# Final normalisation with statistics and results of its own, first tile's statistics on VectorE; router's picks joined, row one-hots in two halves

**Profiler page.** One profiled execution on the slowest core, in us unless ns is written; L12 is line 12 of the kernel. 1 busy time (PEld: TensorE's weight loads), 2 busy tenths in 40 slices (PEclk: granted clock), 3 DMA queues, 4 the chain that ended last, 5 costly groups with the idle time before them and its releaser, 6 DMA issues.

```text
span 1764.8 us, 26581 instructions
## 1 busy us (share of the span) xinstructions
PE 1681.1 (95%) x9268; PEld 869.1 (49%) x9268; DVE 969.7 (55%) x1910; ACT 538.5 (31%) x721; POOL 464.4 (26%) x424
## 2 busy tenths in 40 slices
PE   8999999999999999999999999999999899999970
PEld 4454444444455544455555554444445555555530
DVE  6666877866567743478784554434334433333326
ACT  4442332334346520133331234311111122222215
POOL 2211111148854457600000000013322122212213
PEclk9999999999999999999999999999999999999995
DMA  6210110144301024411123676745656587589336
GB/s 245 76 48 25 48 48 25 48 142 145 108 25 48 24 96 145 125 30 43 69 78 121 213 253 252 258 171 196 213 215 251 201 292 218 160 267 307 81 56 238
DMA packets 72353, 247.34 MB, mean 140 GB/s; under 512 B 11969, under 2 KB 12225, under 8 KB 72257
## 3 DMA queue, kind: packets, MB, share of 16 engines
q1 hardware_dynamic: 47920, 173.77, 27.7%
q0 software_dynamic: 24336, 72.29, 14.3%
HBM read 166.03 MB, written 79.99 MB: 139 GB/s over the span
## 4 chain that ended last, share of the span: by engine, by line
PE 83%; POOL 5%; DVE 4%; DMA 3%; issue 2%; ACT 1%; SPq 0%; DVEq 0%; ACTq 0%; POOLq 0%
PE ps L828 15%; PE ps L829 15%; PE ps L830 15%; PE ps L1085 5%; POOL bucket_rows L631 4%; PE ps L838 3%; PE ps L1237 3%; PE ps L1238 2%; PE ps L1239 2%; PE ps L1173 2%; PE ps L1174 2%; PE ps L1064 2%; PE ps L1069 2%; PE ps L1251 2%; PE ps L1253 2%; PE ps L1252 2%
## 5 line engine op out<-in xcount | busy, mean ns | idle before, releaser
L828 PE MATMUL ps<-wslot,act_hi 128*128 128x512 f16 x1280 | 485.5, 379 | 2.5 <-DVE wslot L1578 1.5
L829 PE MATMUL ps<-wslot,act_hi 128*128 128x512 f16 x1280 | 485.4, 379 | 0.0
L830 PE MATMUL ps<-wslot,act_lo 128*128 128x512 f16 x1280 | 485.3, 379 | 0.0
L830 PEld LDWEIGHTS ps<-wslot,act_lo 128*128 128x128 f16 (+1 forms) x1280 | 125.3, 98 | 151.3 <-issue 0.3
L828 PEld LDWEIGHTS ps<-wslot,act_hi 128*128 128x128 f16 (+1 forms) x1280 | 125.4, 98 | 141.9 <-issue 1.8
L829 PEld LDWEIGHTS ps<-wslot,act_hi 128*128 128x128 f16 (+1 forms) x1280 | 125.3, 98 | 139.2 <-issue 0.5
L631 POOL DMA_INDIRECT bucket_rows<-pay,idx x157 | 174.6, 1112 | 46.8 <-issue 46.0
L624 POOL TENSOR_TENSOR nrm<-ssq,half_pow 128x8 f32<-128x8 f32 x40 | 77.1, 1928 | 236.2 <-DVE ssq L1826 235.9
L795 POOL DMA_INDIRECT sums<-yo,sum_i x27 | 42.9, 1589 | 257.6 <-DVE yo L2204 238.7
L1578 DVE SCALAR_TENSOR_TENSOR wslot<-stage,wslot 128x1024 f16<-128x1024 f32 (+1 forms) x72 | 84.9, 1220 | 11.8 <-ACT wslot L1299 11.7
L1299 ACT ACTIVATE wslot<-stage 128x1024 f32 (+1 forms) x72 | 72.0, 1045 | 52.2 <-PE ps L830 33.0
(11 more groups left out here) (331 smaller groups left out, 2817.3 us busy)
## 6 DMA issues: line engine op xcount, KB each, us to landing
stage<-in_weights SPq DMA_DIRECT2D x72, 512.0 KB, 4.3
expert_slots<-expert_w SPq DMA_DIRECT2D x8, 4096.0 KB, 19.1
z_prep_in<-in_weights SPq DMA_DIRECT2D x20, 512.0 KB, 5.6
expert_w<-z_prep_out SPq DMA_DIRECT2D x20, 512.0 KB, 3.0
f_prep_in<-in_weights SPq DMA_DIRECT2D x18, 512.0 KB, 9.7
expert_w<-f_prep_out SPq DMA_DIRECT2D x18, 512.0 KB, 5.2
agg_prep_in<-in_weights SPq DMA_DIRECT2D x16, 512.0 KB, 6.5
expert_w<-agg_prep_out SPq DMA_DIRECT2D x16, 512.0 KB, 5.7
```

The source lines that it names most:

```text
L828: pe.matmul(ps[:, b, :], lh, w_at(s, pos, 0, 0, 512), start=(pos == 0), stop=False)
L829: pe.matmul(ps[:, b, :], lh, w_at(s, pos, 1, 0, 512), start=False, stop=False)
L830: m = pe.matmul(ps[:, b, :], ll, w_at(s, pos, 0, 0, 512), start=False, stop=(pos == KC - 1))
```

**Old kernel.**

| what | value |
|---|---|
| median of three runs | 1768.4 us (1767.85 to 1770.37) |
| the profiled execution's own time | 1766.27 us |
| its span in the trace | 1764.8 us |
| TensorE busy | 1681.1 us, 95% |
| VectorE busy | 969.7 us, 55% |
| ScalarE busy | 538.5 us, 31% |
| GpSimd busy | 464.4 us, 26% |
| share of TensorE in the chain that ended last | 83% |
| of VectorE | 4% |

**Computes.**

```python
def _L0_ffn_ref(hidden_states, router_w, router_b, w1, b1, w2, b2, ln_w, ln_b):
    flat = hidden_states.reshape(-1, h)
    logits = flat @ router_w.T + router_b
    topk_vals, topk_idx = jax.lax.top_k(logits, TOP_K)
    topk_w = jax.nn.softmax(topk_vals, axis=-1)
    out = jnp.zeros_like(flat)
    for e in range(n_exp):
        cw = jnp.sum(jnp.where(topk_idx == e, topk_w, 0.0), axis=-1)
        y = jax.nn.gelu(flat @ w1[e].T + b1[e], approximate=False)
        y = y @ w2[e].T + b2[e]
        out = out + y * cw[:, None]
    out = out.reshape(b, s, h) + hidden_states
    return _layernorm(out, ln_w, ln_b)

xn = _layernorm(x, axis=-1)
x = x + _L0_gnn_ref(xn, src, dst, ...) + _L0_mix_ref(xn[None], ...)[0]
x = x + _L0_ffn_ref(_layernorm(x, axis=-1)[None], ...)[0]
```

**Modification.** The final normalisation keeps its sums in columns of each tile's own (`end_sums`), three scratch outputs for ScalarE (`passed_on`), and writes the result over `acc`, from which it is stored. Tile 0's statistics are made by VectorE with the batch-norm instructions; ScalarE begins with tile 1. VectorE's order in a round is first step of tile c, second step of tile c - 1, variance of tile c. In the router the constants are made ahead of the last tile's low part, the two picks are taken in joined operations, and the row one-hots in two operations with a signal each. The filler matmuls at the start are 23, 20 of them with 64 weight columns each, in pairs.

```diff
--- before.py
+++ after.py
@@ -132,6 +132,8 @@
 
         half_bytes = 2 * 4 * 4096
         expert_slots = put("expert_slots", [P, 8 * SLOTS, 2, D], F16, r_slot - half_bytes)
+        passed_on = put("passed_on", [P, 3, D], F32, r_slot)
+        end_sums = put("end_sums", [P, 3, T], F32, r_slot + 4 * 3 * D)
         assert r2 + 4 * KC * NP == r_slot and r2 <= r_slot - half_bytes
 
         ident = small("ident", [P, P])
@@ -290,7 +292,6 @@
         w = Work(r_adj, r2)
         yo = w("yo", [P, 2, D])
         fin = w("fin", [P, 2, D])
-        passed_on = w("passed_on", [P, 2, D])
         w.at = r_adj + 4 * 6 * D
 
         tile_u = w("tile_u", [P, MOE_TILES], I32)
@@ -375,6 +376,10 @@
         def tail_full(c):
 
             return (32 if c % 4 == 3 else 48) + 16 * (c // 4 + 1)
+
+        def squares_made(c):
+
+            return 2 * T + 3 * c
 
         def settle(eng):
 
@@ -567,7 +572,8 @@
 
             def end_move(c, j):
                 sp.wait_ge(S["e_x"], c + 1)
-                sp.dma_start(out_t[:, ds(c, 1), :].rearrange("p a d -> p (a d)"), fin[:, j, :])\
+                sp.dma_start(out_t[:, ds(c, 1), :].rearrange("p a d -> p (a d)"),
+                             acc[:, ds(c, 1), :].rearrange("p a d -> p (a d)"))\
                     .then_inc(S[f"out{j}"], 16)
 
             with sp.Fori(0, T // 2) as i:
@@ -847,7 +853,16 @@
             idle_x = ident[:].bitcast(F16)
             idle_w = idle_x[:, 0:P]
             pe.wait_ge(S["const_made"], 6)
-            keep_busy(10, zeros16[:, 0:P], zeros16[:])
+            for _ in range(8):
+                for h in range(2):
+                    pe.matmul(ps[64 * h:64 * h + 64, 0, :], zeros16[:, 64 * h:64 * h + 64], zeros16[:], start=True,
+                              stop=True, tile_position=(0, 64 * h))
+            keep_busy(2, zeros16[:, 0:P], zeros16[:])
+            for _ in range(2):
+                for h in range(2):
+                    pe.matmul(ps[64 * h:64 * h + 64, 0, :], zeros16[:, 64 * h:64 * h + 64], zeros16[:], start=True,
+                              stop=True, tile_position=(0, 64 * h))
+            keep_busy(1, zeros16[:, 0:P], zeros16[:])
 
             def ln0(c):
 
@@ -1198,14 +1213,14 @@
               .then_inc(S["r_before"], 1)
             keep_busy(72, idle_w, idle_x)
 
-            pe.wait_ge(S["r_1h"], 1)
             for k in range(TOP):
+                pe.wait_ge(S["r_1h"], k + 1)
                 for t in range(T):
                     m = pe.matmul(ps[:, 6, 0:MOE_TILES], row_1h[:, k, t, :], tile_node[:, k, t, :],
                                   start=(k == 0 and t == 0), stop=(k == TOP - 1 and t == T - 1))
             m.then_inc(S["nodes_ready"], 1)
             keep_busy(24, idle_w, idle_x)
-            pe.wait_ge(S["r_1h"], 2)
+            pe.wait_ge(S["r_1h"], TOP + 1)
             for k in range(TOP):
                 for t in range(T):
                     for part in range(2):
@@ -1532,24 +1547,20 @@
             for t in range(MOE_TILES):
                 expert_tile(t)
 
-            def end_stats(c, j):
-
-                total, minus_mean, squares = (stats[:, j, n:n + 1] for n in range(3))
-                n = 2 * T + 3 * c
+            def end_stats(c):
+
+                total, minus_mean, squares = (end_sums[:, n, c:c + 1] for n in range(3))
+                n = squares_made(c) - 3
                 act.wait_ge(S[f"x_in{c % 4}"], tail_full(c))
-                act.activation(passed_on[:, 0, :], acc[:, c, :], ACT.Copy, accum_out=total).then_inc(S["f_stat"], 1)
-                if c > 1:
-                    act.wait_ge(S["e_w"], c - 1)
+                act.activation(passed_on[:, c % 2, :], acc[:, c, :], ACT.Copy, accum_out=total).then_inc(S["f_stat"], 1)
                 act.wait_ge(S["f_stat"], n + 1)
                 act.activation(minus_mean, total, ACT.Copy, scale=-1.0 / D).then_inc(S["f_stat"], 1)
-                if c > 1:
-                    act.wait_ge(S["f_var"], T + c - 1)
                 act.wait_ge(S["f_stat"], n + 2)
-                act.activation(passed_on[:, 1, :], acc[:, c, :], ACT.Square, bias=minus_mean, accum_out=squares)\
+                act.activation(passed_on[:, 2, :], acc[:, c, :], ACT.Square, bias=minus_mean, accum_out=squares)\
                     .then_inc(S["f_stat"], 1)
 
-            for c in range(T):
-                end_stats(c, c % 2)
+            for c in range(1, T):
+                end_stats(c)
 
 
 
@@ -2077,8 +2088,6 @@
                     prep(f_bufs, c + F_PREP)
 
             early_loop(dve, f_body)
-            f_body(T, 0, None)
-
 
             dve.wait_ge(S["r_const"], 7)
             dve.tensor_copy(iota_m[:], iota_m[:].bitcast(I32))
@@ -2092,6 +2101,9 @@
             dve.tensor_copy(spare[:, 1:2], spare[:, 0:1].bitcast(I32))
             then(dve.tensor_scalar(mpos[:, 2, 0, :], node_f[:], float(N), None, ALU.is_lt))
             then(dve.scalar_tensor_tensor(node_f[:], node_f[:], 1.0, mpos[:, 2, 0, :], ALU.add, ALU.mult))
+            f_body(T, 0, None)
+
+
             dve.wait_ge(S["f_lg"], T)
             L, one1, one2, rest, tmp8 = (lg[:, n] for n in range(5))
             v1, dv, ex, v2, w1v, w2v = (sel[:, n, :] for n in range(6))
@@ -2115,7 +2127,7 @@
             dve.tensor_tensor(dv, v2, v1, ALU.subtract).then_inc(S["r_step"], 1)
 
 
-            member_e, cum_e, at_e, picked = (mrank[:, n] for n in range(4))
+            member_e, cum_e, at_e = (mrank[:, n] for n in range(3))
             te = lambda a: a.rearrange("p t e -> p e t")
             then(dve.tensor_tensor(member_e, te(one1), te(one2), ALU.add))
             then(dve.tensor_tensor(member_e, member_e, mpos[:, 2, 0, :].unsqueeze(1).broadcast_to([P, EXPERTS, T]),
@@ -2135,10 +2147,11 @@
             then(dve.tensor_tensor(offs, ends, size, ALU.subtract))
             then(dve.scalar_tensor_tensor(offs, ps[:, 7, 0:EXPERTS], -1.0, offs, ALU.add, ALU.add))
             then(dve.tensor_tensor(at_e, cum_e, offs.unsqueeze(2).broadcast_to([P, EXPERTS, T]), ALU.add))
-            for k, one in enumerate((one1, one2)):
-                then(dve.tensor_tensor(te(picked), one, te(at_e), ALU.mult))
-                then(dve.tensor_reduce(mpos[:, 0, k, :], te(picked), AX.X, ALU.add))
-                then(dve.tensor_tensor(mpos[:, 0, k, :], mpos[:, 0, k, :], mpos[:, 2, 0, :], ALU.mult))
+            both = lg[:, 3:5]
+            then(dve.tensor_tensor(both, lg[:, 1:3], te(at_e).unsqueeze(1).broadcast_to([P, TOP, T, EXPERTS]), ALU.mult))
+            then(dve.tensor_reduce(mpos[:, 0], both, AX.X, ALU.add))
+            then(dve.tensor_tensor(mpos[:, 0], mpos[:, 0], mpos[:, 2, 0, :].unsqueeze(1).broadcast_to([P, TOP, T]),
+                                   ALU.mult))
             then(dve.tensor_copy(slot_i[:], mpos[:, 0]))
             dve.tensor_scalar(mpos_i[:, 0], slot_i[:], P - 1, None, ALU.bitwise_and)
             then(dve.tensor_scalar(mpos_i[:, 1], slot_i[:], 7, None, ALU.arith_shift_right))
@@ -2150,7 +2163,10 @@
             for k in range(TOP):
                 dve.tensor_tensor(tile_node[:, k], tile_1h[:, k], node_f[:].unsqueeze(2).broadcast_to([P, T, MOE_TILES]),
                                   ALU.mult)
-            same(row_1h[:], mpos[:, 0], P).then_inc(S["r_1h"], 1)
+            for k in range(TOP):
+                dve.tensor_tensor(row_1h[:, k], iota_m[:].unsqueeze(1).broadcast_to([P, T, P]),
+                                  mpos[:, 0, k, :].unsqueeze(2).broadcast_to([P, T, P]), ALU.is_equal)\
+                    .then_inc(S["r_1h"], 1)
             dve.wait_ge(S["nodes_ready"], 1)
             then(dve.tensor_copy(slot_node[:], ps[:, 6, 0:MOE_TILES]))
             dve.tensor_scalar(node_i[:], slot_node[:], -1.0, 0.0, ALU.add, ALU.max).then_inc(S["nodes_made"], 1)
@@ -2232,25 +2248,44 @@
 
             dve.wait_ge(S["bias_in"], 16 * 2)
 
-            def finish(c, j):
+            def weigh(c):
+
+                if c > 1:
+                    dve.wait_ge(S["e_x"], c - 1)
+                if c == 0:
+                    m = dve.scalar_tensor_tensor(fin[:, 0, :], acc[:, 0, :], mv[:, 0, 0:1], lnw_bc[:], ALU.subtract,
+                                                 ALU.mult)
+                else:
+                    dve.wait_ge(S["f_stat"], squares_made(c) - 1)
+                    m = dve.scalar_tensor_tensor(fin[:, c % 2, :], acc[:, c, :], end_sums[:, 1, c:c + 1], lnw_bc[:],
+                                                 ALU.add, ALU.mult)
+                m.then_inc(S["e_w"], 1)
+
+            def finish(c):
+
                 dve.wait_ge(S["f_rstd"], T + c + 1)
-                if c > 1:
-                    dve.wait_ge(S[f"out{j}"], 16 * (c // 2))
-                dve.scalar_tensor_tensor(fin[:, j, :], acc[:, c, :], stats[:, j, 1:2], lnw_bc[:], ALU.add, ALU.mult)\
-                    .then_inc(S["e_w"], 1)
                 dve.wait_ge(S["e_w"], c + 1)
```

(31 more changed lines are left out.)

**Effect.** New time over old: 0.9977, so close to no change.

The kernel after takes 1763.24 us (median of 20 executions, 1759.74 to 1767.69), the kernel before in the same rounds 1767.17 us. The ratio is 0.9977 with a 95% interval of 0.9970 to 0.9984, that is 4.1 us faster, 2.8 to 5.3. The profiled execution took 1763.87 us, its span is 1762.4 us.

What follows compares the result with a forecast made beforehand. The prediction took TensorE to bound the kernel, except in the last 41 us, where VectorE, ScalarE and GpSimd normalise ten tiles. Gains of 4.5, 0.8 and 0.5 us took 1768.4 to 1762.6 us, range 1759 to 1767.

Steps and rivals of the forecast that it cites:

- The tail gains 4.5 us, worked out along VectorE's last step.: Final normalisation: private statistics and results in acc remove two waits; 4.0 us, or 7 without the power's wait; 4.5 taken.
- The sum along that path: Tail on VectorE: start 1723.62, then 1.9, 1.3, 27.5 and 2.1 us, ending at 1756.4 instead of 1760.4, gain 4.0 us.
- The power's wait returns in every round, so a round takes 3.05 us.: Final normalisation: only one VectorE step precedes the power's reader, so every round waits: 3.05 us instead of 2.7.
- The opening of the tail: 1.9 us of statistics, 1.3 us of first step, nine full rounds.: Start of the final normalisation: tile 0's statistics on VectorE 1.9 us, its first step 1.3, then nine rounds 27.5.
- The last power and step: End of the final normalisation, after nine rounds: last power and VectorE step together 2.1 us.
- The router gains 0.8 us.: Router: joined picks save about 0.6 us, split row one-hots 0.3, constants moved ahead nothing; gain taken as 0.8 us.
- The joined picks: Router: taking the picks in joined operations saves about 0.6 us of small operations.
- The constants made ahead: Router: constants moved ahead save nothing, since TensorE's filler matmuls end after VectorE's totals.
- The hidden half of the one-hots: Router: of 2.8 us of row one-hots, the second half hides ten small matmuls, 0.3 us.
- The 23 filler matmuls are worth 0.5 us.: Warm-up at the kernel's start: 23 matmuls instead of ten, which took 4.45 us; 0.5 us gained.
- one of the two cases: Warm-up: halves of a pair run side by side, ending at 8.1 us; otherwise one after another, at 12.4 us.
- Sum.: Whole kernel: tail 4.5, router 0.8 and warm-up 0.5 us give 5.8 us, from 1768.4 to 1762.6 us.

**Why the time came out as forecast, and where the reasoning was off.**

The kernel became 4.1 us faster (2.8 to 5.3). The main cause: VectorE no longer waits for a store before it may overwrite a result buffer, so GpSimd's last power (the -0.5th power of the last tile's variance) comes sooner, and the kernel ends 7.6 us behind that power. In the kernel before VectorE stood 2.56 us for tile 0's store. With the results written over `acc` and nothing else changed, the kernel took 1763.8 us against 1766.2, 2.5 us faster (0.7 to 4.2), and the last power ended 2.7 us sooner, counted like every position below from tile 0's first statistic, with which the tail begins. The whole change of the tail moved that power by 3.0 us, and without the rest of the change it made the kernel 3.9 us faster (2.3 to 5.5). The stretch of the router became 0.8 us shorter in the traces; the times do not show it.

- *The tail gains 4.5 us, worked out along VectorE's last step.* The sum along that path gave 4.0 us, and 4.5 was taken. The direction was right, the path was wrong, and this is the step that failed. VectorE's last step came 5.1 us sooner (36.8 to 31.7 us behind the first statistic), more than the 4.0 that the sum gave. But the end of the kernel moved by 3.0 us only. The kernel does not end behind the last store but behind GpSimd's closing drain, an instruction at the end of each engine's program, which for GpSimd ended 7.5 to 7.6 us after the last power in each of the eight kernels traced. That drain ended last already before the change, by 1.1 us, and by 3.2 us after it. When the powers of the last two tiles were left out, the drain ended ahead of the stores and the tail shrank from 38.2 to 33.8 us with the stores untouched. The estimate kept the 4.4 us from VectorE's last step to the end of the span as fixed; they were 4.4 before and 6.5 after.
- *The power's wait returns in every round, so a round takes 3.05 us.* Right in mechanism and size: 0.44 us in eight of ten rounds, 3.05 us a round, against 2.97 before. The power beside a VectorE step took 1.58 us and ended 0.41 us after it (1750.91 + 1.28 = 1752.19 against 1752.60); alone it took 0.55 us. With the variance moved ahead of the other tile's second step the wait was gone from the rounds, a round took 2.58 us, and the kernel took 1759.9 us, 7.2 us less than the kernel before (4.9 to 9.4). The Trainium skill, in "SBUF — State Buffer", section "SBUF: two separate sides", says that VectorE and GpSimd share one pair of ports as an exclusive lock, held for the whole instruction, and that a VectorE instruction with two SBUF inputs takes it against a GpSimd instruction that reads SBUF, as this power does. In this direction the trace agrees: the power ends only after the VectorE step beside it has ended. The lock the other way does not show: in the kernel before a VectorE step began at 1741.76 us, while the power went on to 1742.13, and took 1.28 us like the others.
- *The opening of the tail: 1.9 us of statistics, 1.3 us of first step, nine full rounds.* Every term was a little too large, and together they are the 1.1 us by which VectorE ended sooner than the sum said. The statistics took 1.64 us and the first step 1.19. The nine rounds took 26.9 instead of 27.5 us, as the first of them took 2.51: the wait for a power does not arise in it. The last power and step took 1.9 instead of 2.1. Statistics of tile 0 on VectorE are worth 0.7 us at the last power: with them back on ScalarE it ended at 31.1 instead of 30.4 us.
- *The router gains 0.8 us.* The size was right, its parts were not quite. The joined picks gave 0.70 us (1.74 to 1.04), where 0.6 were expected. The constants made ahead gave nothing, as expected: VectorE read the last logits 0.7 us sooner and waited so much longer for the counts from TensorE. The hidden half of the one-hots gave 0.15 us instead of 0.3, as 72 filler matmuls keep TensorE until the second half is ready as well. The stretch as a whole took 33.5 us in three traces with the old router and 32.7 in five with the new one. The times do not resolve this: with the router's side and the filler matmuls changed alone the kernel took 1766.4 us against 1767.1, a ratio of 1.0001 (0.9991 to 1.0011).
- *The 23 filler matmuls are worth 0.5 us.* They gave nothing that the traces show. Twenty of them are half as wide; two halves run side by side, as one of the two cases had it, and the 23 end at 8.5 us (7.3 to 7.8 in four other traces), not at the 12.4 that one after another would have taken. But the first product starts at 16.9 us both in the kernel before and in the kernel after; it starts at 16.7 us in the mean of three traces with the old filler matmuls and 16.6 in that of five with the new. What stands ahead of it are the second tile's transposes and six more filler matmuls, which the change leaves as they are. The new filler matmuls were not run without the router's change.
- *Sum.* Forecast 4.5 + 0.8 + 0.5 = 5.8 us, measured 4.1; the traces give 3.0 + 0.8 + 0 = 3.8. That the forecast time of 1762.6 us lies only 0.6 us from the measured 1763.24 is in part luck: it started from 1768.4 us, the median of three runs, where twenty gave 1767.17, and these 1.2 us hid most of the 1.7 us by which the gain was overestimated. In the tail two errors met: VectorE's path gained 1.1 us more than its sum said, and the kernel's end 2.1 us less than that path.

What stays open: why GpSimd's drain takes 7.6 us, and whether a GpSimd that is done with its work long before would end as late; no kernel without any GpSimd work in the tail was tried. The private statistics and the new order were not run each by itself. Together, with tile 0's statistics still on ScalarE, they put the last power at 31.1 us, 0.4 us later than the results over `acc` alone (30.7); VectorE's statistics for tile 0 bring it to 30.4. With the variance moved ahead of the other tile's second step it came at 26.4 us with the same private statistics, so it is likely the order that hides what they bring; that the private statistics are needed for those 26.4 us is not shown.

**What to carry to other kernels.**

Look at which engine's closing drain ends last before pricing a tail: here the end hung on GpSimd's last small instruction, 7.6 us behind it, and a gain on the engine in front and on the stores counted only as far as that instruction moved. A small operation on a second engine should have two long steps of the first engine between its input and its reader; here that was a swap of two lines and worth 4.0 us in the trace, 3.2 by the times. Where single traces start the stage in question up to 5.5 us apart, measure the stage from its own first event.

**What the runs showed of the hardware.**

GpSimd's closing drain ended 7.5 to 7.6 us after its last power in all eight traces, whether the power took 0.55 us or 1.5 us, and it moved with the power when the last two powers were left out. Counted in the same way VectorE's drain ended 0.1 us after its last step (1756.0 against 1755.92 in the kernel after), ScalarE's within 0.1 us (1748.5 against 1748.4), and the sync queue's lasted 7 ns.

Pairs of half-width matmuls cost as much as one of full width, 0.43 us, but TensorE's weight loads stood idle for 0.81 to 0.84 us at each change between the two forms, against 0.25 to 0.28 us within one. The matmuls themselves lost less: by an estimate from their starts (from 2.56 to 8.07 us with twelve pairs or full ones in between, at 0.43 us each) about 0.1 us a change. The Trainium skill, in "TensorEngine Tiling (Array Packing)", section "Key Properties", says that tiles run independently and that a change of tiling mode drains the engine; the trace agrees with both: the first weight load of a new form starts together with its matmul, and not ahead of it. The weight loads at two of the three changes, with the idle time in brackets:

```profile
6.11 0.13 PEld L851 LDWEIGHTS ps<-zeros 128*128 128x128 f16 x2 [0.81 <-issue]
...
7.08 0.18 PEld L863 LDWEIGHTS ps<-zeros 128*64 128x64 f16 x4 [0.84 <-issue]
```

In the kernel after TensorE reached its faster pace ahead of tile 0's transposes and lost it again. The eight transposes of tile 0 took 1.09 us (1.97 before), those of tile 1, behind 1.85 us without work, 1.97 us. This is not the same in every execution: in the five traces with the new filler matmuls tile 0's transposes took 1.09, 1.78, 1.09, 1.95 and 1.97 us, in the three with the old ones 1.97 us, and tile 1's took 1.97 us in all eight. Busy time by stretch of the kernel after (columns: stretch, its length, TensorE, its weight loads, VectorE, ScalarE, GpSimd, granted clock, DMA share, GB/s):

```profile
9.60:11.00 1.40, 1.09 (x8) 0.85 (x8) 0.00 (x0) 0.65 (x1) 0.87 (x2) 1.00 1.02 418
12.50:14.60 2.10, 2.01 (x9) 1.86 (x10) 1.25 (x2) 1.90 (x4) 0.87 (x2) 0.50 1.02 416
14.60:18.10 3.50, 3.50 (x9) 1.22 (x8) 3.50 (x5) 2.91 (x3) 0.00 (x0) 0.50 1.03 416
18.60:22.00 3.40, 3.40 (x18) 1.51 (x17) 3.37 (x7) 0.58 (x1) 2.92 (x3) 1.00 1.03 411
```

The granted clock is 1.00 (2.4 GHz) at tile 0's transposes, 0.50 (1.2 GHz) at tile 1's and at the first products, and 1.00 again from 18.6 us on. In the kernel before the same stretches are all recorded as 1.00, though its matmuls went at 0.43 us each until 17.9 us; there the pace tells the clock, the record does not.
